# Edge counts of a group of 16 target nodes, built as two halves of 8 nodes with four chunks of edges each

## The diff under test

The counts of a group are built as two halves of 8 targets. Each half has its own first chunk, and four chunks (`CH`) are read for it. The mask that moves has 25 x 8 = 200 columns (192 for the second bank), and there are sixteen products instead of twelve; each half writes its own 8 of every 16 columns of the two banks. VectorE builds eight masks of 200 elements instead of six of 400, and two small key products instead of one. The table of chunk numbers holds a second number for each group, the first chunk of its second half; TensorE and VectorE load it into a register besides the first. The table moves into a free part of `hid_T`. Setup computes the second table and a further test that no half needs more than four chunks. The message sums keep six chunks of all 16 targets. Left out below: the constants made by GpSimd for the second table, and the size of the table in memory.

```diff
--- before.py
+++ after.py
@@ -31,6 +31,8 @@
 GN = 16
 NG = -(-N // GN)
 CG = 6
+HALF = GN // 2
+CH = 4
 A_SPLIT = 25
 GW = SRC_T * GN
 HG = 16
@@ -235,15 +237,15 @@
 
         ones = sb("ones", [P, P])
         twice = sb("twice", [P, D])
-        count_key = sb("count_key", [P, HI * GN], i16)
+        count_key = sb("count_key", [P, HI * HALF], i16)
         io256 = sb("io256", [P, 2 * P], f16)
         io16 = sb("io16", [P, GN])
         is_group = sb("is_group", [P, 4])
-        minus_base = sb("minus_base", [P, NG])
+        minus_base, minus_mid = sb("minus_base", [P, NG]), sb("minus_mid", [P, NG])
         group_first, group_past = sb("group_first", [P, 4]), sb("group_past", [P, 4])
         first_chunk, last_chunk = sb("first_chunk", [P, 4]), sb("last_chunk", [P, 4])
-        first_chunk_i = sb("first_chunk_i", [P, 4], i32)
-        starts = sb("starts", [1, 4 * P], i32)
+        group_mid, mid_chunk, span = sb("group_mid", [P, 4]), sb("mid_chunk", [P, 4]), sb("span", [P, 4])
+        first_chunk_i = sb("first_chunk_i", [P, 8], i32)
         verdict = sb("verdict", [P, 4])
         flags = sb("flags", [1, 2], i32)
         minus_max = sb("minus_max", [P, 1])
@@ -265,12 +267,14 @@
 
         at, pair_hot, pair_in = 0, [], []
         for q in range(2):
-            pair_hot.append(hid_T[:, at:at + CG * HI * GN // 2].bitcast(f16).rearrange("p (c f) -> p c f", c=CG))
-            at += CG * HI * GN // 2
-            pair_in.append(hid_T[:, at:at + CG])
-            at += CG
+            pair_hot.append(hid_T[:, at:at + 2 * CH * HI * HALF // 2].bitcast(f16).rearrange("p (c f) -> p c f", c=2 * CH))
+            at += 2 * CH * HI * HALF // 2
+            pair_in.append(hid_T[:, at:at + 2 * CH])
+            at += 2 * CH
         lo_ring = hid_T[:, at:at + LO_RING * P].bitcast(f16).rearrange("p (c f) -> p c f", c=LO_RING)
-        assert at + LO_RING * P <= NP
+        at += LO_RING * P
+        starts = hid_T[0:1, at:at + 4 * P + NG].bitcast(i32)
+        assert 3 * NCT <= at and at + 4 * P + NG <= NP
         count_bank = [(4, 5), (0, 1)]
 
         x16 = ld_all[:, 0:SRC_T * P // 2].bitcast(f16).rearrange("p (t f) -> p t f", t=SRC_T)
...
@@ -1004,12 +1010,24 @@
             link(v.tensor_reduce(verdict[:, 1:2], compared[:, 0:NC - 1], axis=AX.X, op=ALU.add))
             link(v.tensor_scalar(is_group[:], group_first[:], float(N) - 0.5, None, ALU.is_lt))
 
-            for nodes, chunks in ((group_first, first_chunk), (group_past, last_chunk)):
+            for nodes, chunks in ((group_first, first_chunk), (group_mid, mid_chunk), (group_past, last_chunk)):
                 for t in range(4):
                     link(v.tensor_scalar(compared[:, 0:NC], rows[0][:, 0:NC], nodes[:, t:t + 1], 0.0, ALU.is_lt, ALU.add,
                                          accum_out=chunks[:, t:t + 1]))
-            link(v.tensor_copy(first_chunk_i[:], first_chunk[:]))
+            v.tensor_copy(first_chunk_i[:, 0:4], first_chunk[:])
+            link(v.tensor_copy(first_chunk_i[:, 4:8], mid_chunk[:]))
             v.sem_inc(s("setup"), 1)
+            link(v.tensor_tensor(span[:], last_chunk[:], mid_chunk[:], ALU.subtract))
+            link(v.tensor_scalar(span[:], span[:], CH - 0.5, None, ALU.is_gt))
+            link(v.tensor_reduce(over_sum[:], span[:], axis=AX.X, op=ALU.add))
+            link(v.tensor_tensor(span[:], mid_chunk[:], first_chunk[:], ALU.subtract))
+            link(v.tensor_scalar(span[:], span[:], CH - 0.5, None, ALU.is_gt))
+            link(v.scalar_tensor_tensor(mid_chunk[:], group_first[:], -float(K) / GN, mid_chunk[:], ALU.mult, ALU.add))
+            link(v.tensor_scalar(mid_chunk[:], mid_chunk[:], K * (LAG + 1) - CH + 0.5, None, ALU.is_gt))
+            link(v.tensor_tensor(span[:], span[:], mid_chunk[:], ALU.add))
+            link(v.tensor_tensor(span[:], span[:], is_group[:], ALU.mult))
+            link(v.tensor_reduce(feature_top[:], span[:], axis=AX.X, op=ALU.add))
+            link(v.tensor_tensor(over_sum[:], over_sum[:], feature_top[:], ALU.add))
             link(v.tensor_tensor(last_chunk[:], last_chunk[:], first_chunk[:], ALU.subtract))
             link(v.tensor_scalar(last_chunk[:], last_chunk[:], CG - 0.5, None, ALU.is_gt))
             link(v.tensor_reduce(verdict[:, 2:3], last_chunk[:], axis=AX.X, op=ALU.add))
...
@@ -1031,7 +1050,7 @@
 
             low_i, low_f = early[0].bitcast(i32), early[1]
             link(v.tensor_copy(low_i, dst_f[:]))
-            link(v.tensor_scalar(low_i, low_i, -GN, None, ALU.bitwise_and))
+            link(v.tensor_scalar(low_i, low_i, -HALF, None, ALU.bitwise_and))
             link(v.tensor_copy(low_f, low_i))
             link(v.tensor_scalar(minus_group, low_f, -1.0, None, ALU.mult))
             within = dst_first[:]
@@ -1040,7 +1059,7 @@
             link(v.tensor_scalar(low_i, low_i, -2 * P, None, ALU.bitwise_and))
             link(v.tensor_copy(low_f, low_i))
             link(v.scalar_tensor_tensor(lo_key, src_f[:], 1.0, low_f, ALU.add, ALU.subtract))
-            link(v.scalar_tensor_tensor(pair_key, low_f, float(GN) / (2 * P), within, ALU.mult, ALU.add))
+            link(v.scalar_tensor_tensor(pair_key, low_f, float(HALF) / (2 * P), within, ALU.mult, ALU.add))
             v.wait_ge(s("l3_src_loaded"), 32)
             low_i, low_f = early[0][:, 0:n_cols].bitcast(i32), early[1][:, 0:n_cols]
             link(v.tensor_scalar(low_i, l3_pos[:], P - 1, None, ALU.bitwise_and))
@@ -1246,14 +1265,17 @@
 
                 def pair_keys(g, q, first):
 
-                    six = bass.ds(first, CG)
-                    return v.scalar_tensor_tensor(pair_in[q % 2], minus_group[:, six], minus_base[:, bass.ds(g, 1)], pair_key[:, six],
-                                                  ALU.is_equal, ALU.mult)
+                    mid = v.value_load(starts[0:1, bass.ds(g + 4 * P, 1)], min_val=0, max_val=NC)
+                    for at, base, half in ((first, minus_base, 0), (mid, minus_mid, 1)):
+                        four = bass.ds(at, CH)
+                        ins = v.scalar_tensor_tensor(pair_in[q % 2][:, half * CH:half * CH + CH], minus_group[:, four], base[:, bass.ds(g, 1)],
+                                                     pair_key[:, four], ALU.is_equal, ALU.mult)
+                    return ins
 
                 def pair_hots(g, q):
 
                     v.wait_ge(s("summed"), g + (TG - 1))
-                    for k in range(CG):
+                    for k in range(2 * CH):
                         v.tensor_scalar(pair_hot[q % 2][:, k, :], count_key[:], pair_in[q % 2][:, k:k + 1], None, ALU.is_equal)
 
                 def row_hots(g, q, first):
@@ -1650,14 +1672,20 @@
 
 
                 first = pe.value_load(starts[0:1, bass.ds(g, 1)], min_val=0, max_val=NC)
+                mid = pe.value_load(starts[0:1, bass.ds(g + 4 * P, 1)], min_val=0, max_val=NC)
                 pe.wait_ge(s("hot_ready"), g + 1)
                 pe.wait_ge(s("counts_read"), g)
                 b0, b1 = (bank[n] for n in count_bank[q % 2])
                 w0 = HI * GN
-                for k in range(CG):
-                    low = lo_ring[:, bass.ds((first + k) & (LO_RING - 1), 1), :].rearrange("p a f -> p (a f)")
-                    pe.matmul(b0[:, 0:w0], low[:, 0:P], pair_hot[q % 2][:, k, 0:w0], start=k == 0, stop=k == CG - 1)
-                    pe.matmul(b1[:, 0:GW - w0], low[:, P:2 * P], pair_hot[q % 2][:, k, 0:GW - w0], start=k == 0, stop=k == CG - 1)
+                for half, at in enumerate((first, mid)):
+                    cols = slice(half * HALF, (half + 1) * HALF)
+                    to0 = b0[:, 0:w0].rearrange("p (h d) -> p h d", d=GN)[:, :, cols]
+                    to1 = b1[:, 0:GW - w0].rearrange("p (h d) -> p h d", d=GN)[:, :, cols]
+                    for k in range(CH):
+                        low = lo_ring[:, bass.ds((at + k) & (LO_RING - 1), 1), :].rearrange("p a f -> p (a f)")
+                        hots = pair_hot[q % 2][:, half * CH + k, :].rearrange("p (h d) -> p h d", d=HALF)
+                        pe.matmul(to0, low[:, 0:P], hots, start=k == 0, stop=k == CH - 1)
+                        pe.matmul(to1, low[:, P:2 * P], hots[:, 0:HI - 1, :], start=k == 0, stop=k == CH - 1)
                 if q % 4 == 0:
                     pe.wait_ge(s("tile_copied"), tile * 2 + (q // 4 + 1))
                 for k in range(CG):
```

More of the change, by code:

```diff
@@ L124, in build @@
         adjacency_block = adjacency.rearrange("(b p q) f -> p b (q f)", p=P, q=TG)
-        starts_dram = dram("starts_dram", [4 * P], i32)
+        starts_dram = dram("starts_dram", [8 * P], i32)
         ident = sb("ident", [P, P])
@@ L378, in _ @@
             sp.wait_ge(s("starts_moved"), 16)
-            sp.dma_start(starts[:], starts_dram.rearrange("(a n) -> a n", a=1)).then_inc(s("starts_moved"), 16)
+            sp.dma_start(starts, starts_dram[0:4 * P + NG].rearrange("(a n) -> a n", a=1)).then_inc(s("starts_moved"), 16)
```

(5 more changed lines are left out.)

## The program it belongs to

```python
edge_index = jnp.stack([src, dst])          # dst sorted
x = x + _L0_gnn_ref(relu(layernorm(x)), edge_attr_64, src, dst, edge_type_16, ...)
        # msg = (h @ W_rel)[src, rel] * a ; relu(segment_sum(msg, dst))
x = x + _L1_gnn_ref(relu(layernorm(x)), edge_index)
        # twice: segment_sum(h[src], dst)
x = x + _L2_gnn_ref(relu(layernorm(x)), edge_index, ...)
        # four times: segment_sum(h[src] * norm, dst), between dense layers
x = x + _L3_gnn_ref(relu(layernorm(x)), edge_index, edge_attr_48, ...)
        # mean of edge_attr_48 by source, then a three-layer MLP
```

## Where the time went without the edit

| | |
|---|---|
| time, median of 3 runs | 4796.78 us (4796.51 to 4797.08) |
| the profiled execution: time, span | 4797.03 us, 4795.3 us |
| busy share PE / PEld / DVE / ACT / POOL | 68% / 44% / 53% / 32% / 66% |
| first and last slices with the group loop | about 215 to 2330 us |
| granted TensorE clock in the loop | 0.97 of full speed |

### One profiled run, no edit

One profiled execution on the slowest core, in us unless ns is written; L12 is line 12 of the kernel. 1 busy time (PEld: TensorE's weight loads), 2 busy tenths in 40 slices (PEclk: granted clock), 3 DMA queues, 4 the chain that ended last, 5 costly groups with the idle time before them and its releaser, 6 DMA issues.

```text
span 4795.3 us, 94079 instructions
## 1 busy us (share of the span) xinstructions
PE 3268.6 (68%) x23495; PEld 2089.3 (44%) x23496; DVE 2519.7 (53%) x7582; ACT 1530.5 (32%) x3833; POOL 3180.4 (66%) x3156
## 2 busy tenths in 40 slices
PE   5588888888888888898365365164476264477176
PEld 2244444444444444444254254154255254256165
DVE  5487877778777877778631211411231311231487
ACT  3233333333333333333322122121122122122187
POOL 0277777777777777776277777877757777777600
PEclk8699999999999999999787687587578587679698
DMA  5444444444444344443175365165147265247276
GB/s 174 139 99 103 100 99 99 102 104 100 99 98 101 98 98 99 101 103 96 35 248 170 98 228 166 59 229 170 68 143 235 79 209 164 100 134 224 78 272 230
DMA packets 505436, 641.28 MB, mean 134 GB/s; under 512 B 323428, under 2 KB 380098, under 8 KB 499053
## 3 DMA queue, kind: packets, MB, share of 16 engines
q1 hardware_dynamic: 342845, 489.07, 31.9%
q0 software_dynamic: 101760, 110.75, 10.6%
q10 hardware_dynamic: 60720, 40.23, 2.7%
HBM read 446.94 MB, written 189.43 MB: 133 GB/s over the span
## 4 chain that ended last, share of the span: by engine, by line
POOL 30%; PE 23%; issue 12%; DVE 5%; DMA 2%; ACT 1%; DVEq 1%; SPq 0%; POOLq 0%; ACTq 0%
POOL l_sorted L659 30%; PE bank L1659 7%; PE bank L1664 5%; PE bank L1660 4%; DVE hid_T L1501 1%; PE bank L1690 1%; PE bank L1786 1%; PE bank L1852 1%; PE bank L1792 1%; DMA rel_and_z<-l_sorted 1%; DMA ld_all<-l_sorted 1%; PE bank L1688 1%; PE bank L1736 1%; DVE hid_T L1257 1%; DVE hid_T L1236 0%
## 5 line engine op out<-in xcount | busy, mean ns | idle before, releaser
L659 POOL DMA_INDIRECT l_sorted<-arena,l_pos x1568 | 1647.9, 1051 | 624.6 <-issue 479.9
L644 POOL DMA_INDIRECT ld_all<-rel_table,rel_and_z x1564 | 1527.3, 977 | 724.8 <-issue 645.1
L1659 PE MATMUL bank<-hid_T 128*128 128x400 f16 x2346 | 825.8, 352 | 258.4 <-issue 129.8
L1660 PE MATMUL bank<-hid_T 128*128 128x384 f16 x2346 | 793.4, 338 | 0.0
L1257 DVE TENSOR_SCALAR hid_T<-count_key,hid_T 128x400 f16<-128x400 int16 x2346 | 627.1, 335 | 216.1 <-PE bank L1664 197.4
L1736 PE MATMUL bank<-ld_all 128*128 128x256 fp8e4 (+1 forms) x3822 | 469.9, 290 | 141.3 <-DMA ld_all<-adjacency 74.8
L1659 PEld LDWEIGHTS bank<-hid_T 128*128 x2346 | 228.8, 98 | 752.6 <-issue 748.6
L1664 PE MATMUL bank<-ld_all,arena 128*32 x4692 | 534.8, 233 | 0.1
L717 ACT CAST ld_all<-bank 128x400 fp8e4<-128x400 f32 x391 | 191.0, 489 | 1019.3 <-PE bank L1664 951.6
L1736 PEld LDWEIGHTS bank<-ld_all 128*128 128x128 f16 x3822 | 390.1, 107 | 211.4 <-issue 146.5
L1736 PE MATMUL bank<-rel_and_z,ld_all 128*128 128x256 fp8e4 x3528 | 431.4, 286 | 71.0 <-DMA rel_and_z<-adjacency 70.4
(11 more groups left out here) (258 smaller groups left out, 4463.0 us busy)
## 6 DMA issues: line engine op xcount, KB each, us to landing
ld_all<-adjacency SPq DMA_DIRECT2D x72, 1568.0 KB
rel_and_z<-adjacency SPq DMA_DIRECT2D x72, 1568.0 KB
l_sorted<-zeros SPq DMA_DIRECT2D x147, 424.0 KB
arena<-in_edge_attr SPq DMA_DIRECT2D x195, 256.0 KB
ld_all<-l_sorted SPq DMA_DIRECT2D x33, 1277.5 KB, 6.1
adjacency<-ld_all ACTq DMA_DIRECT2D x391, 98.0 KB
rel_table<-ld_all SPq DMA_DIRECT2D x49, 520.0 KB, 3.3
l_sorted<-arena,l_pos POOLq DMA_INDIRECT x1568
```

Source lines behind the costliest of these rows:

```text
L644: pool.indirect_dma_start(ring[:, c % RING, 0:TW], None, rel_table, bass.IndirectOffsetOnAxis(ap=rel_i[:, c:c + 1], axis=0)).then_inc(s(f" ...
L659: pool.indirect_dma_start(l3_sorted, bass.IndirectOffsetOnAxis(ap=l3_pos[0:parts, n * SB_K + k:n * SB_K + k + 1], axis=0), rows16[q][0:par ...
L1659: pe.matmul(b0[:, 0:w0], low[:, 0:P], pair_hot[q % 2][:, k, 0:w0], start=k == 0, stop=k == CG - 1)
L1660: pe.matmul(b1[:, 0:GW - w0], low[:, P:2 * P], pair_hot[q % 2][:, k, 0:GW - w0], start=k == 0, stop=k == CG - 1)
```

## Measured

Run time went up by 16.9%.

The changed kernel takes 5609.74 us (median of 8 runs, 5601.85 to 5620.04) beside 4796.93 us for the kernel before (8 runs): 1.1694 times as long, with a 95% interval of 1.1681 to 1.1707. The 813 us all lie in the loop over the groups. A trip of eight groups, from branch to branch on TensorE, takes 60.1 us where it took 43.2 us; 391 groups are 48.9 trips, and 48.9 x 16.9 us is 826 us, a little over what was lost.

A forecast was written before the change was run, and what follows sets the result against it. TensorE was taken to bound the loop narrowly, GpSimd 0.23 us a group behind. 0.40 us saved less 0.2 us for the load, over 391 groups, made 78 us, taken as 60: 4737 us, range 4690 to 4930.

The forecast's parts named there:

- That TensorE sets the pace of the loop: Group loop: VectorE waits for TensorE's sums in 45 of 74 groups; TensorE sets the pace narrowly, GpSimd 0.23 us behind.
- The step that failed: TensorE's count products: half the columns bring a chunk from 0.48 to 0.31 us, saving 0.40 us a group.
- The strongest way to the other side: TensorE's chunks: register work sets 0.48 us, eight take 3.84 us, 0.96 more a group; about 5170 us; slower overall 0.4.
- The second load, taken as 0.2 us a group: TensorE, start of a group: a second register load of a chunk number costs 0.2 us a group against the gain.
- That VectorE should not lose: VectorE's masks: eight of 200 elements replace six of 400, at 338 ns for an old one, so no loss.

## Review

### Why the prediction was wrong

The prediction was a gain of 60 us, 4737 us with a range of 4690 to 4930 us. The kernel became 813 us slower, 5609.74 us. The main cause: TensorE's sequencer, the part that goes through its instructions and does the work in registers, sets the time of a group, not its array, and the change gave it more to do: 399 register operations and 16 register loads for a trip of eight groups instead of 311 and 8. With the same sixteen products but the register work of the kernel before (one base register for both halves, so one load, and six chunk addresses for the sixteen products) the kernel took 5009.97 us: 600 of the 813 us were gone. The remaining 213 us, 4.6 us a trip, are at the end of a trip of VectorE's loop. Some 2.85 us of them are a stop behind its branch, which came when the loop grew longer: the kernel before with its VectorE loop lengthened from 257 to 321 recorded instructions, by increments that nobody waits for, showed the same stop and lost 207 us, of which the stop is about two thirds and the increments the rest. In the changed kernel the rest is in the main VectorE's own second load and key product at the head of a trip, about 1.25 us.

- **That TensorE sets the pace of the loop** was right, and more so than was seen. After the change GpSimd waited 140.6 us in 400 us for TensorE's sums and VectorE 89.8 us.
- **The step that failed: that 0.35 of the 0.48 us of a chunk (two products) are streaming columns, so that half the columns bring it to 0.31 us.** The chunk took 0.46 us with 200 columns as with 400. The two fill the same time side by side: while the columns stream, the sequencer works out the next address, four register operations that start 0.097 to 0.13 us apart, and the longer of the two counts. Halving the columns in the kernel before, with the twelve products kept, brought no gain (4812.28 us, 1.0039 times); doubling them in the changed kernel cost nothing (5609.88 us). With weights at a fixed address a chunk took 0.16 us and the changed kernel 4744.01 us. The trace of before held the sign, in a row that the prediction did not use (a wait between 800 and 1200 us: us in total, times, longest):

```profile
PEld bank L1659 <- issue: 136.9, 407, 2.3
```

The weight load of a chunk's first product waited for issue 407 times. A wait for issue ahead of nearly every one of 444 products is not a remainder beside the columns; it is the bound.

- **The strongest way to the other side** had been put as: register work sets 0.48 us a chunk, eight take 3.84 us, 5170 us in all. The mechanism was right and the total too small. It put 0.96 us a group on the two chunks more, where the count products grew by 0.69 us (from 22.7 to 28.2 us for eight groups); what it left out is the second load as work of the same sequencer, two more address operations a group for the message sums, and VectorE's end of a trip.
- **The second load, taken as 0.2 us a group,** costs the sequencer 0.79 us: the gap of a group that follows another directly grew from 0.91 to 1.70 us (medians). It was thought hidden where the rank products, eighteen products behind every second group, stand between two groups. It isn't: the time from the first rank product to the next group's first count product grew from about 1.27 to 2.13 us, and it was still 2.08 us with twice the columns, where the rank products took no longer than in the kernel before (1.17 us from the first to the last). An estimate from these rows: seven or eight loads of 0.79 us a trip are 5.5 to 6.3 us; of the 88 register operations more, 16 belong to the loads, and the other 72 at 0.097 us are 7.0 us; 12.5 to 13.3 us together. Measured were 60.1 less 47.8 us, 12.3 us. The two parts were not run apart from each other.
- **That VectorE should not lose** was right for its masks (eight took 1.54 us, six had taken about 1.5 us) and wrong for its loop. 324 recorded instructions a trip instead of 257 came with 2.92 us after the branch instead of 0.25 us, and with 306 packets on an instruction queue instead of 70; in each of 47 trips one of them starts 1.0 to 1.6 us behind the branch, ahead of VectorE's next instruction. At that point TensorE stands still until VectorE's first masks are there. Whether VectorE's loop was longer by useful instructions or by idle increments made no difference to this stop (2.92 and 3.09 us). The Trainium skill, page "Runtime: NRT & Kernel Launch", section "Instruction fetch mechanics", says that a taken branch whose target lies outside the two-page window of instructions held makes the engine wait for a fetch. The trace agrees in kind, with the 236 packets of 8 KB more. The same section of the Trainium skill gives most engines room for 512 instructions. The trace does not bear that out as a count of records: here a loop of 321 recorded ones was already fetched anew, and moving the changed kernel's loop by 90 instructions left the time at 5610.26 us. Where between 257 and 321 the limit lies, and what else counts towards it, was not tried.
- **The clock was a false trail.** The granted clock in the loop fell from 0.97 to 0.76, and rank products and sums took longer in the trace, so at first it was held to cost some 300 us. With twice the columns it came back to 0.89 and the time stayed; with half the columns in the kernel before it fell to 0.81, which went with 0.4% more time. In that last kernel the rank products did take longer, 1.57 instead of 1.17 us, but the sequencer worked ahead under them, and the chunks behind took 0.39 instead of 0.46 us; from one group's register load to the next it took 5.07 us for the second group of a trip, as before.

### What to carry to other kernels

Before counting columns, list the register operations ahead of a product whose address comes from a register: at about 0.1 us each, the four of a pair of products took 0.46 us here, more than the 0.35 us of the 784 columns of both at a granted clock of 0.97, and splitting such a product into smaller ones multiplies the part that binds. If the number of products has to grow, let them share addresses: sixteen products from six addresses took the time of twelve. A loop that is long on an engine needs its instruction count watched as well as its work, and the rows for that are the wait for issue behind the branch and the packets of the instruction queues.

### What the runs showed of the hardware that was not expected

- One register load with its bounds takes 0.79 us of TensorE's sequencer, by the gap ahead of a group, which grew from 0.91 to 1.70 us. Eighteen products between two groups did not hide it: the time from the first of them to the next count product grew from 1.27 to 2.13 us.
- VectorE's loop went round in 0.25 us with 257 recorded instructions and in 2.9 to 3.3 us with 321 to 324; TensorE's with 524 to 740 records (weight loads among them, products not) showed 0.06 us behind its branch in all runs.
- Neither the columns nor the clock showed in the time where the sequencer binds: 200 columns at a granted clock of 0.76 and 400 columns at 0.89 both took 5610 us, and the sequencer's pace for the second group of a trip was 6.85 and 6.82 us.
